# One-hot row matmuls spread one field at a time between the pair matmuls

## What was changed

Before, the ten fields of the next tile are multiplied in two blocks of five, ahead of units 3 and 9 of the pair matmuls (9 and 13 in tile 1). After, one field goes ahead of each of ten successive units, from unit 2 to unit 11 (from unit 6 to unit 15 in tile 1). The waits for the bank and the one-hot matrix stand at a bank's first field (`rows_free`), the signal to VectorE at its last. The rows of tile 1 are still made in two blocks.

```diff
                 for u in range(half * UNITS // 2, (half + 1) * UNITS // 2):
                     if not isinstance(t, int) or 1 <= t < TILES - 1:
-                        for part, at in enumerate((9, 13) if isinstance(t, int) and t == 1 else (3, 9)):
-                            if u == at:
-                                short_rows(t + 1, part)
+                        j = u - (6 if isinstance(t, int) and t == 1 else 2)
+                        if 0 <= j < SHORTS:
+                            short_rows(t + 1, j // PER_BANK, (j % PER_BANK,))
...
-            def short_rows(t, part):
+            def short_rows(t, part, which):
+
+                if 0 in which:
+                    rows_free(t, part)
+                for j in which:
+                    o = SHORT.index(ROW_PARTS[part][j])
+                    chunks = short_rows_of[o] // CHUNK
+                    for c in range(chunks):
+                        last = nc.tensor.matmul(rows_ps(part)[:, j * PARTS * K:(j + 1) * PARTS * K],
+                                                onehot[:, ONEHOT_AT[c] + o - BY_CHUNK[c], :],
+                                                table_parts[:, FIRST_CHUNK[o] + c].rearrange("p a k -> p (a k)"),
+                                                start=(c == 0), stop=(c == chunks - 1))
+                if PER_BANK - 1 in which:
+                    last.then_inc(rows_full, 1)
+
+            def rows_free(t, part):
 
                 eng.wait_ge(onehot_ready, t)
                 if isinstance(t, int) and t == 1:
...
-                for j, f in enumerate(ROW_PARTS[part]):
-                    o = SHORT.index(f)
-                    chunks = short_rows_of[o] // CHUNK
-                    for c in range(chunks):
-                        last = nc.tensor.matmul(rows_ps(part)[:, j * PARTS * K:(j + 1) * PARTS * K],
-                                                onehot[:, ONEHOT_AT[c] + o - BY_CHUNK[c], :],
-                                                table_parts[:, FIRST_CHUNK[o] + c].rearrange("p a k -> p (a k)"),
-                                                start=(c == 0), stop=(c == chunks - 1))
-                last.then_inc(rows_full, 1)
...
-                short_rows(1, part)
+                short_rows(1, part, range(PER_BANK))
```

## What the kernel has to compute

```python
e = stack([tbl_f[ids[:, f]] for f in range(26)], axis=1)      # (2048, 26, 32)
x1 = einsum('bik,bjk,hij->bhk', e, e, W1) + b1[None, :, None]
x2 = einsum('bik,bjk,hij->bhk', x1, e, W2) + b2[None, :, None]
z = sum(concatenate([x1, x2], axis=1), axis=-1)               # (2048, 256)
h = concatenate([z, dense_ctx], axis=1)                       # (2048, 272)
h = maximum(h @ W_top1 + b_top1, 0)                           # (2048, 512)
h = maximum(h @ W_top2 + b_top2, 0)                           # (2048, 256)
y = h @ W_top3                                                # (2048, 1)
```

## Where the time went without the edit

| | before |
|---|---|
| time, median of 3 runs | 601.69 us (593.19 to 616.6) |
| time of the profiled execution | 593.19 us |
| its span | 591.4 us |
| TensorE busy | 517.1 us (87%) |
| VectorE busy | 454.1 us (77%) |
| ScalarE busy | 255.5 us (43%) |
| GpSimd busy | 360.4 us (61%) |
| granted TensorE clock, mean | 0.951 |
| pair matmuls, L858 | 2048 records, 221.0 us busy |
| one-hot matmuls, L895 | 1350 records, 71.2 us busy |

### Its profile

How to read it: one execution, slowest core, us unless ns; L and a number is a source line. 1 busy time by engine, 2 the same in 40 slices (tenths; PEclk the granted TensorE clock), 3 DMA queues, 4 the chain that set the end, 5 groups by cost and what they waited for, 6 DMA issues and landing times.

```text
span 591.4 us, 13628 instructions
## 1 busy us (share of the span) xinstructions
PE 517.1 (87%) x5314; PEld 496.4 (84%) x5314; DVE 454.1 (77%) x1253; ACT 255.5 (43%) x528; POOL 360.4 (61%) x275
## 2 busy tenths in 40 slices
PE   4942986983999987999989899999989899999997
PEld 4732975983989986998989898998989898989987
DVE  7742985849797979679795979697959797996662
ACT  7711763434353533353524444443535352545501
POOL 6775687156386865467775868586858687730100
PEclk9975988997899998999989999999999999999999
DMA  6540013031313121202131212212231303000000
GB/s 196 160 66 10 6 22 42 3 46 29 42 20 45 22 42 22 39 8 41 19 40 21 32 29 29 31 26 36 21 37 17 44 13 47 7 7 1 2 1 2
DMA packets 30925, 19.58 MB, mean 33 GB/s; under 512 B 5171, under 2 KB 30326, under 8 KB 30761
## 3 DMA queue, kind: packets, MB, share of 16 engines
q0 software_dynamic: 8512, 4.38, 10.2%
q1 hardware_dynamic: 22377, 14.73, 10.1%
HBM read 19.08 MB, written 0.01 MB: 32 GB/s over the span
## 4 chain that ended last, share of the span: by engine, by line
PE 68%; DVE 15%; issue 9%; ACT 3%; SPq 1%; DMA 1%; another core or an unknown queue 1%; DVEq 0%; ACTq 0%
PE psum L858 29%; PE psum L878 15%; PE psum L895 10%; DVE work L624 7%; PE psum L916 4%; PE psum L938 3%; DVE onehot L454 3%; PE psum L872 2%; PE psum L832 2%; PE psum L834 2%; DMA onehot<-in_tbl 1%; ACT v L699 1%; DVE ids_left L449 1%; ACT diag L712 1%
## 5 line engine op out<-in xcount | busy, mean ns | idle before, releaser
L377 POOL DMA_INDIRECT emb<-in_tbl,idx x266 | 357.7, 1345 | 164.8 <-issue 77.7
L858 PE MATMUL psum<-diag,work 128*109 128x108 f32 x2048 | 221.0, 265 | 16.2 <-DVE work L624 5.0
L858 PEld LDWEIGHTS psum<-diag,work 128*109 128x109 f32 x2048 | 210.1, 180 | 22.4 <-issue 10.9
L728 ACT COPY t_area<-psum 109x432 f32<-109x432 f32 x256 | 129.8, 521 | 186.1 <-PE psum L858 170.2
L624 DVE TENSOR_TENSOR work<-embT 128x32 f32<-128x32 f32 (+12 forms) x416 | 129.2, 387 | 0.0
L895 PE MATMUL psum<-table_parts,onehot 125*128 125x96 bf16 x1350 | 71.2, 212 | 21.8 <-issue 9.7
L895 PEld LDWEIGHTS psum<-table_parts,onehot 125*128 125x128 bf16 x1350 | 65.1, 101 | 27.0 <-issue 19.0
L878 PE MATMUL psum<-t_area,v 128*128 128x128 f32 x608 | 73.9, 280 | 4.4 <-issue 4.3
L878 PEld LDWEIGHTS psum<-t_area,v 128*128 128x128 f32 x608 | 71.8, 196 | 5.0 <-issue 5.0
L712 ACT COPY diag<-embT 32x416 f32<-32x416 f32 x128 | 69.9, 546 | 10.8 <-DVE embT L608 9.1
L454 DVE TENSOR_SCALAR onehot<-ids_left 125x1280 bf16<-125x1280 bf16 (+1 forms) x150 | 57.3, 453 | 0.5
(11 more groups left out here) (103 smaller groups left out, 459.5 us busy)
## 6 DMA issues: line engine op xcount, KB each, us to landing
ids_all<-in_short_ids SPq DMA_DIRECT2D x15, 625.0 KB
emb<-in_tbl,idx POOLq DMA_INDIRECT x266
t_area<-in_L_rec_W SPq DMA_DIRECT2D x1, 1664.0 KB
work<-in_W_top SPq DMA_DIRECT2D x2, 512.0 KB
onehot<-in_tbl SPq DMA_DIRECT2D x5, 156.2 KB
onehot<-in_tbl SPq DMA_DIRECT2D x5, 125.0 KB
t_area<-in_L_rec_W SPq DMA_DIRECT2D x1, 338.0 KB, 3.7
idx<-in_ids SPq DMA_DIRECT2D x4, 52.0 KB, 1.9
```

The lines of the kernel that those rows point to most:

```text
L377: eng.indirect_dma_start(emb[n][:, f * K:(f + 1) * K], None, tables[f], bass.IndirectOffsetOnAxis(ap=idx[:, t * F + f:t * F + f + 1], axis=0),
L728: nc.scalar.copy(dst, src).then_inc(t_out, 1)
L858: last = nc.tensor.matmul(dst[:, :, c * TS:(c + 1) * TS], pairs[:, half, g % HALF, c, :], diag[:, g, :, :], start=True, stop=True)
```

## Timing with the edit

The edit cost 2.0% of the run time.

| | before | after |
|---|---|---|
| time, median of 12 runs each | 601.53 us (589.36 to 616.6) | 609.08 us (600.99 to 616.32) |
| ratio to before, 95% interval | | 1.0205 [1.0116, 1.0295] |
| time of the profiled execution | 593.19 us | 616.32 us |
| its span | 591.4 us | 614.5 us |
| from the first `cin` to the end, in the trace | 484.8 us | 498.1 us |

The changed kernel is slower, as the interval of the ratio lies above 1: by about 2% by the ratio, some 12 us of 600, and by 1.3% by the medians (7.6 us). The ratio compares only the runs within 1.5% of each kernel's fastest (three of the 12 before, eight of the 12 after), so it isn't that of the medians. The two profiled executions lie 23 us apart, since that of before was one of the shorter ones and that of after one of the longest.

What follows compares the result with a forecast made beforehand. The prediction took TensorE to bound the steady tiles; about 12 us of new waits less 8 us of saved issue gaps gave about +4 us, less what VectorE makes up, nearly nothing: 603 us, range 590 to 616 us.

Steps and rivals of the forecast that it cites:

- New waits of 9 to 16 us: TensorE waiting for the one-hot matrix, used earlier and made later: 9 to 16 us over some seven tiles of each kind.
- The sum: TensorE's wait where layer 1 lies before unit 8: reduce 1.2 us later, use 0.8 earlier, less 0.69 slack: 1.3 us.
- The other tiles, 0 to 1 us: Tiles without layer 1 before unit 8: VectorE has idle time of its own, so TensorE waits only 0 to 1 us.
- Issue gaps of 6 to 9 us saved, of 9.7: TensorE's idle gaps at the short one-hot matmuls, read as slow instruction arrival: 6 to 9 us of 9.7 go away.
- the likeliest case, within 2%: Whole kernel: time after the change within 2% of before, given a chance of 0.62.
- The strongest other way, 590 us with no new waits: VectorE's slack larger in most tiles, no new waits, all issue gaps gone: about 590 us; over 2% faster had chance 0.16.

## Review

### Why the prediction was right or wrong

The main cause of the loss is the wait of TensorE for the one-hot matrix: in the profiled executions it grew from 6.8 to 19.0 us, or from 7.3 to 21.5 us with the gaps that the profile puts down to issue although they end when a matrix is done. The stretch from the first `cin` to the end grew by 13.3 us. The wait's 14.2 us were partly offset by 4.6 us less of other issue gaps, and TensorE was busy 5.0 us longer, at a mean granted clock of 0.97 instead of 0.98.

That the wait is caused by the positions of the first and last field, and not by the interleaving, was shown by moving the unbroken blocks to those positions, ahead of units 2 and 11: 25.2 us of waits and a ratio of 1.012 [1.003, 1.021]. That it costs the time was shown by keeping the single fields and making the matrix about 4 us earlier on VectorE: 1.5 us of waits, and 580.56 us, 0.957 of before. This kernel gained more than the wait: its stretch is 29.9 us shorter than after the change, against 20.0 us of wait, so the two don't match in size. And with single fields put between the blocks' old positions, ahead of units 3 to 9, the waits were back at 6.0 and 5.0 us, but the time came out at 1.011 of before on one occasion and at 0.989 on another, which neither confirms nor refutes the cause.

**New waits of 9 to 16 us: right, the size in part by luck.** The prediction laid VectorE's way from the reduce of a tile's last rows to the next one-hot matrix (16.1 us) against TensorE's way from those rows to the first use of that matrix. It expected 1.3 us of wait in every second tile, where layer 1 lies ahead of the last fields of the tile before, and up to 1 us in the others. In a tile of the first kind VectorE's way was 16.1 us after the change too, TensorE's had fallen from 17.3 to 15.2 us, and TensorE waited 1.14 us. From tile 4 on, five of the six tiles of this kind waited 0.8 to 1.4 us. The sum has a slip: it allowed for one field fewer on the side of the reduce alone, while what lies between the last field and the next first use became shorter by three units, 2.4 us, and not by 2.0; with that it would have given 1.7 us. All such waits grew by 14.2 us, but 4.8 of it in tiles 1 to 3 (11.1 us against 6.4), whose waits of up to 5.6 us the sum didn't look at. That is the luck in the total.

**The other tiles, 0 to 1 us: too low in places.** VectorE's idle time there was taken for slack of the ring. In three of these five tiles TensorE waited 1.94, 1.46 and 1.13 us. Ahead of the first of them VectorE did idle, but for 1.27 us before the reduce, waiting for the rows themselves, and not between the reduce and the matrix, where it could have caught up.

**Issue gaps of 6 to 9 us saved, of 9.7: this is the step that failed.** The prediction took the gaps on the one-hot matmuls for instructions that arrive too slowly, and reasoned that nine short matmuls between longer ones would not run dry. In the changed kernel they did, inside a single field, with gaps of 0.42 and 0.37 us. On the one-hot matmuls 7.8 us remained by the profile's labels; without the gaps that end with a matrix it was 5.3 us, against 9.2 before. So 3.9 us were saved there, and 4.6 us over all of TensorE's lines: the term was too large by 2 to 5 us. With 14.2 us of new waits the two terms sum to about +10 us, where +4 was forecast and taken for nearly nothing. 609.08 us lies inside the range of 590 to 616, but the likeliest case, within 2%, was at the edge: the ratio is 1.0205, its interval on both sides of 1.02.

**The strongest other way, 590 us with no new waits: it did not happen here.** When the matrix was made earlier the waits did vanish, and the time was 580.56 us.

What stays open is what sets the issue gaps. They ranged from 8.3 to 27.0 us over the profiled executions, and not with the order of the fields alone: single fields had both the smallest and the largest sum. That instructions arrive too slowly was not tested, and where the gaps stand doesn't bear it out: before, half of them (9.7 of 19.0 us) stood at the short one-hot matmuls, but with single fields and the earlier matrix 7.1 of 8.3 us stood at the pair matmuls. The Trainium skill, "Advanced Engine Details and Errata", section "ISA Cache", describes an instruction cache of few, large lines; no run here shows whether the gaps come from it. Also open is the gain of single fields once the wait is gone: with the earlier matrix they were at 0.957 of before and blocks at 0.980, but by the medians at 0.962 and 0.966, on two chips.

### What to carry to other kernels

When work is moved on the engine that is the bottleneck, look for a ring through another engine: what the moved work releases, how long the other engine takes from there, and when its product is used next. Here TensorE's part of the ring became 15.2 us against VectorE's 16.1, and a wait of 0.8 to 1.9 us came back in eight of the eleven tiles from tile 4 on. The remedy was on the other engine, whose order put the product needed first (the matrix) behind one that was needed later (the second half of the pairs); with that put right the same change belonged to the fastest kernel of this study (580.56 us). And the label of a gap is worth a check against the other engine's rows: two of those eight waits stood under "issue" in the profile, though they ended 0.05 to 0.06 us after the matrix was done.

### What the runs showed that was not expected

Set-up that no kernel here changed, up to the first `cin`, took from 101.9 to 116.4 us in the profiled executions, a spread of 14.6 us, more than the effect under study (about 12 us). The same kernel with single fields between units 3 and 9 took 486.8 us from the first `cin` to the end in one execution and 502.2 in another, with nearly the same waits for the matrix (6.0 and 5.0 us); issue gaps (22.6 and 27.0 us), and TensorE's busy time (447.2 and 456.8 us, at a mean granted clock of 0.98 and 0.96 in that stretch) made up 14 of the 15.3 us. One profiled execution tells where a wait stands, but not a time to 2%.
